# The same pieces in another order on every engine, with other steps of skew and other PSUM banks

## The edit

The set of pieces stays the same; nothing is computed in another way. The list of each engine is put in another order. Some pieces move to another step, so `s - 3` becomes `s - 4` for some; on TensorE and on the others the loop begins at another point of the cycle. On VectorE `top_second`, the last piece that `candidates` needs, now stands behind the last `expert_weights`, and between it and `pairs_first` stand `mean_d`, `largest` 2, `weighted` 0, `largest` 3 and `weighted` 1. On GpSimd `candidates` comes behind two `pair_sums` of its tile, where one stood ahead of it. The pieces that share M0, M1, B0 and PT are spread over them in another way, and every `freed` is rewritten to fit (one is shown). The two table loads of ScalarE write columns of their own in `unused`.

```diff
--- before.py
+++ after.py
@@ -113,7 +113,7 @@
         neghalf = sb("neghalf", [P, 2])
         neground = sb("neground", [P, 1])
         ones = sb("ones", [P, P])
-        unused = sb("unused", [P, 1])
+        unused = sb("unused", [P, 2])
 
         a_x = sb("a_x", [P, NX, P])
         a_ctx = sb("a_ctx", [P, NCTX, P])
@@ -191,14 +191,14 @@
         H = bank("H", 1024)
 
 
-        rows_a_at, proj_a_at, values_a_at = M1[:, 0:2 * P], M0[:, :], M1[:, 0:P]
-        weights_a_at, heads_a_at = (M1, M1, B0, M1), PT[:, 0:HEADS * VW]
-        out_rows_a_at, out_a_at = PT[:, 0:P], B0[:, 0:P]
-        rows_b_at, sim_at, ffn_at = B0[:, 0:P], M1[:, :], M1[:, 0:P]
-        rows_c_at, queries_c_at, keys_c_at, values_c_at = PT[:, 0:P], M1[:, 0:P], PT[:, 0:P], B0[:, 0:2 * P]
-        weights_c_at, heads_c_at = (M0, M1), M0[:, 0:HEADS * VW]
-        out_rows_c_at, out_c_at = M0[:, 0:P], M0[:, 0:P]
-        rows_d_at, product_d_at = M0[:, 0:P], B0[:, 0:P]
+        rows_a_at, proj_a_at, values_a_at = M1[:, 0:2 * P], B0[:, :], M0[:, 0:P]
+        weights_a_at, heads_a_at = (B0, M1, M1, B0), PT[:, 0:HEADS * VW]
+        out_rows_a_at, out_a_at = M0[:, 0:P], M1[:, 0:P]
+        rows_b_at, sim_at, ffn_at = PT[:, 0:P], B0[:, :], B0[:, 0:P]
+        rows_c_at, queries_c_at, keys_c_at, values_c_at = M0[:, 0:P], PT[:, 0:P], M0[:, 0:P], M1[:, 0:2 * P]
+        weights_c_at, heads_c_at = (PT, M1), B0[:, 0:HEADS * VW]
+        out_rows_c_at, out_c_at = B0[:, 0:P], M0[:, 0:P]
+        rows_d_at, product_d_at = M1[:, 0:P], B0[:, 0:P]
 
         names = """first_loaded rest_loaded tr_done tr_copied w_ready sim_done bo_done rq_ready rq_done setup_dve setup_pool
         x_in0 x_in1 x_in2 x_in3 ctx_in0 ctx_in1 stored0 stored1
@@ -299,13 +299,13 @@
             def rows_a(t):
                 pe.wait_ge(S["a_xn_ready"], t + 1)
                 pe.wait_ge(ctx_in[t % NCTX], 64 * (t // NCTX + 1))
-                freed(pe, ("c_qt_ready", 1, 1, t - 3), ("x2_ready", 1, 1, t - 3), ("a_ptcopy", GROUPS, 4, t - 1), ("a_vready", 1, 1, t - 1), ("c_ptcopy", 2, 2, t - 4), ("b_sim_ready", 1, 1, t - 2), ("xct_ready", 1, 1, t - 1))
+                freed(pe, ("c_v_ready", 1, 1, t - 2), ("x1_ready", 1, 1, t - 1), ("a_ptcopy", GROUPS, 3, t - 1), ("c_ptcopy", 2, 2, t - 4), ("d_yqt_ready", 1, 1, t - 6), ("xct_ready", 1, 1, t - 1))
                 pe.transpose(rows_a_at[:, 0:P], a_xn[:, t % 2, :], ident)
...
...
             for s in range(STEPS):
+                at(s - 2, scores, 1)
+                at(s - 4, experts, 7, (0,))
+                at(s - 2, weights, 1)
+                at(s - 4, experts, 7, (1,))
+                at(s - 2, weigh, 0)
+                at(s - 4, feed_forward)
+                at(s - 2, weigh, 1)
+                at(s - 2, weights, 2)
+                at(s - 3, hidden, 0)
+                at(s - 2, weights, 3)
+                at(s - 2, weigh, 2)
+                at(s - 2, weigh, 3)
+                at(s - 3, hidden, 1)
+                at(s - 2, output_rows_a)
+                at(s - 5, weigh_c, 0)
+                at(s - 2, output_a)
+                at(s - 3, experts, 0, (0,))
+                at(s - 4, rows_c)
+                at(s - 3, values_c)
+                at(s - 4, queries_c)
+                at(s - 5, weigh_c, 1)
+                at(s - 4, scores_c)
+                at(s - 5, output_rows_c)
+                at(s - 2, rows_b)
+                at(s - 3, experts, 0, (1,))
+                at(s - 2, similarities)
+                at(s - 1, rows_a)
+                at(s - 3, experts, 1)
+                at(s - 1, project_a)
                 at(s - 6, rows_d)
-                at(s - 1, rows_a)
-                at(s - 2, rows_b)
-                at(s - 3, experts, 1)
-                at(s - 2, similarities)
-                at(s - 1, project_a)
                 at(s - 3, experts, 2)
+                at(s - 1, values_a)
+                at(s - 3, experts, 3)
+                at(s - 3, experts, 4)
+                at(s - 5, output_c)
                 at(s - 4, weights_c, 0)
-                at(s - 3, values_c)
-                at(s - 3, keys_c)
-                at(s - 3, experts, 3)
+                at(s - 1, scores, 0)
+                at(s - 6, product_d)
+                at(s - 3, experts, 5)
+                at(s - 3, experts, 6)
                 at(s - 4, weights_c, 1)
-                at(s - 1, scores, 0)
-                at(s - 1, values_a)
-                at(s - 3, experts, 4)
-                at(s - 4, weigh_c, 0)
-                at(s - 3, experts, 5)
-                at(s - 4, weigh_c, 1)
                 at(s - 1, weights, 0)
-                at(s - 3, experts, 6)
-                at(s - 1, scores, 1)
-                at(s - 1, weights, 1)
-                at(s - 1, weigh, 0)
-                at(s - 3, experts, 7, (0,))
-                at(s - 1, weigh, 1)
-                at(s - 1, weights, 2)
-                at(s - 3, experts, 7, (1,))
-                at(s - 1, weights, 3)
-                at(s - 1, weigh, 2)
-                at(s - 6, product_d)
-                at(s - 3, feed_forward)
-                at(s - 1, weigh, 3)
-                at(s - 2, hidden, 0)
-                at(s - 1, output_rows_a)
-                at(s - 4, output_rows_c)
-                at(s - 1, output_a)
-                at(s - 2, hidden, 1)
-                at(s - 2, experts, 0, (0,))
-                at(s - 3, rows_c)
-                at(s - 4, output_c)
-                at(s - 3, queries_c)
-                at(s - 2, experts, 0, (1,))
-                at(s - 3, scores_c)
+                at(s - 2, keys_c)
 
         @block.scalar
         def _(act):
             act.wait_ge(S["setup_pool"], 4)
-            act.activation(unused[:, :], neghalf[:, 0:1], ACT.Exp)
+            act.activation(unused[:, 0:1], neghalf[:, 0:1], ACT.Exp)
             act.wait_ge(S["setup_dve"], 1)
 
             def copy(to, of):
...
@@ -536,7 +537,8 @@
                 return act.activation(to, src, ACT.Identity, bias=shift, scale=factor)
 
             def load_table(t, function):
-                act.activation(unused[:, :], neghalf[:, 0:1], function)
+                to = 0 if function == ACT.Exp else 1
+                act.activation(unused[:, to:to + 1], neghalf[:, 0:1], function)
 
             def normalise_a(t):
                 act.wait_ge(S["a_shift"], t + 1)
...
             for s in range(STEPS):
-                at(s - 4, normalise_c)
-                at(s - 3, gelu, 1)
-                at(s - 4, take_rows_c)
-                at(s - 4, take_queries_c)
-                at(s - 3, load_table, ACT.Exp)
-                at(s - 1, normalise_a)
-                at(s - 2, normalise_b)
-                at(s - 6, take_rows_d)
-                at(s - 1, take_rows_a)
-                at(s - 2, take_rows_b)
-                at(s - 4, exps_c, 0)
-                at(s - 2, take_similarities)
-                at(s - 4, exps_c, 1)
+                at(s - 1, take_values_a)
+                at(s - 1, spread_keys_a)
                 at(s - 4, take_weights_c, 0)
-                at(s - 1, spread_keys_a)
+                at(s - 1, exps, 0)
+                at(s - 1, exps, 1)
                 at(s - 4, take_weights_c, 1)
-                at(s - 3, spread_keys_c)
-                at(s - 1, take_values_a)
-                at(s - 2, strided_rows_c)
-                at(s - 1, exps, 0)
-                at(s - 5, normalise_d)
-                at(s - 3, take_values_c)
-                at(s - 1, exps, 1)
+                at(s - 1, strided_rows_c)
+                at(s - 2, spread_keys_c)
                 at(s - 1, take_weights, 0)
                 at(s - 1, take_weights, 1)
                 at(s - 1, exps, 2)
...
@@ -706,9 +693,24 @@
                 at(s - 1, take_weights, 2)
                 at(s - 1, take_weights, 3)
                 at(s - 2, load_table, ACT.Gelu)
+                at(s - 5, normalise_d)
+                at(s - 2, gelu, 0)
+                at(s - 2, gelu, 1)
                 at(s - 1, take_output_a)
+                at(s - 3, normalise_c)
+                at(s - 3, take_rows_c)
+                at(s - 3, take_queries_c)
+                at(s - 2, load_table, ACT.Exp)
+                at(s - 1, normalise_b)
+                at(s, normalise_a)
                 at(s - 4, take_output_c)
-                at(s - 2, gelu, 0)
+                at(s - 1, take_rows_b)
+                at(s - 2, take_values_c)
+                at(s - 1, take_similarities)
+                at(s, take_rows_a)
+                at(s - 3, exps_c, 0)
+                at(s - 5, take_rows_d)
+                at(s - 3, exps_c, 1)
 
         @block.gpsimd
         def _(pool):
...
             for s in range(STEPS):
-                at(s - 1, rotated_a)
-                at(s - 3, pair_sums, 6)
-                at(s - 3, pair_sums, 7)
-                at(s - 2, pair_sums, 0)
-                at(s - 2, candidates)
-                at(s - 2, pair_sums, 1)
-                at(s - 2, pair_sums, 2)
```

(129 more changed lines are left out.)

12 lines of the change are left out of this document (6 added, 6 removed).

## The computation

```python
x = x + xattn0(layernorm(x), ctx)   # A: 16 heads of 8, rope on q and k, softmax over 128 keys
x = x + ffn0(layernorm(x))          # B: product-key experts, below
x = x + xattn1(layernorm(x), ctx)   # C: 16 heads of 8, biases, keys strided by 1, 2, 4, 8
x = x + ffn1(layernorm(x))          # D: rows and weights rounded to int8, one 128x128 product

def ffn0(x):                        # 8 heads, 32 x 32 = 1024 experts, the best 16 of them each
    x_norm = x * rsqrt(mean(x * x) + eps) * norm_w
    q = (x_norm @ wq).reshape(B, T, 8, 2, 128)
    sim = einsum('bthpd,hkpd->pbthk', q, keys)
    s1, i1 = top_k(sim[0], 16);  s2, i2 = top_k(sim[1], 16)
    final_scores, pk = top_k(all pairs s1 + s2, 16)
    hidden = gelu(x_norm . expert_down[final_idx]) * relu(final_scores)
    return einsum('bthk,bthkd->btd', hidden, expert_up[final_idx])
```

## The kernel as it stood

| | |
|---|---|
| Time before, median of 3 runs | 1065.74 us (1064.03 to 1065.96) |
| Profiled execution: its time, its span | 1061.01 us, 1059.2 us |
| TensorE (PE) busy, share of the span | 969.0 us, 91% |
| VectorE (DVE) busy | 946.0 us, 89% |
| GpSimd (POOL) busy | 781.7 us, 74% |
| ScalarE (ACT) busy | 713.9 us, 67% |
| Mean granted TensorE clock | 0.945 of full speed |

### Its profile

How to read it: one execution, slowest core, us unless ns; L and a number is a source line. 1 busy time by engine, 2 the same in 40 slices (tenths; PEclk the granted TensorE clock), 3 DMA queues, 4 the chain that set the end, 5 groups by cost and what they waited for, 6 DMA issues and landing times.

```text
span 1059.2 us, 24564 instructions
## 1 busy us (share of the span) xinstructions
PE 969.0 (91%) x7049; PEld 802.0 (76%) x7049; DVE 946.0 (89%) x4669; ACT 713.9 (67%) x2306; POOL 781.7 (74%) x655
## 2 busy tenths in 40 slices
PE   5768999999999999999999999999999999999885
PEld 4547787887778788887778777887778788887673
DVE  3257899999999999999999999999999999999983
ACT  0334777777777777778777677778777777778542
POOL 0045688888888788888888788888888888888841
PEclk9557999999999999999999999999999999999885
DMA  4000000000000000000000000000000000000000
GB/s 139 6 6 6 7 6 2 5 9 10 10 8 9 8 7 4 9 9 9 9 9 9 10 6 4 9 8 10 9 9 9 9 6 5 9 2 4 4 3 10
DMA packets 20405, 11.21 MB, mean 11 GB/s; under 512 B 3889, under 2 KB 20017, under 8 KB 20145
## 3 DMA queue, kind: packets, MB, share of 16 engines
q1 hardware_dynamic: 20272, 9.65, 3.3%
HBM read 7.54 MB, written 2.10 MB: 9 GB/s over the span
## 4 chain that ended last, share of the span: by engine, by line
DVE 43%; PE 31%; issue 12%; POOL 8%; ACT 4%; SPq 1%; DMA 1%; DVEq 0%; POOLq 0%; ACTq 0%
DVE b_w L968 12%; PE PT L350 8%; DVE b_rest L927 7%; PE M L398 5%; POOL ab_r L734 4%; DVE b_top L921 4%; DVE b_top L933 4%; PE SC L326 4%; PE M L340 4%; DVE a_nmax L875 3%; PE H L388 3%; ACT a_p L571 3%; POOL b_sum L757 2%; DVE c_nmax L1006 2%; PE B L340 2%
## 5 line engine op out<-in xcount | busy, mean ns | idle before, releaser
L757 POOL TENSOR_TENSOR b_sum<-b_sim 128x1024 f32<-128x1024 f32 x256 | 483.6, 1909 | 51.5 <-DVE b_w L968 51.5
L968 DVE SCALAR_TENSOR_TENSOR b_w<-b_sum,b_thr 128x1024 f32<-128x1024 f32 x256 | 336.9, 1319 | 5.3 <-PE H L388 2.2
L388 PE MATMUL H<-const,b_w 128*128 128x128 f32 x2048 | 283.6, 278 | 3.7 <-DVE b_w L968 3.3
L388 PEld LDWEIGHTS H<-const,b_w 128*128 128x128 f32 x2048 | 241.6, 146 | 5.4 <-DVE b_w L968 4.7
L571 ACT ACTIVATE a_p<-SC,a_nmax 128x128 f32<-128x128 f32 x512 | 143.1, 384 | 39.2 <-DVE a_nmax L875 39.1
L734 POOL TENSOR_TENSOR ab_r<-ab_var,neghalf 128x2 f32<-128x2 f32 (+1 forms) x33 | 53.1, 1608 | 111.9 <-DVE ab_var L909 85.3
L350 PEld LDWEIGHTS PT<-a_v,a_pt 128*128 128x128 f32 x1024 | 130.6, 200 | 2.5 <-ACT a_pt L533 0.5
L350 PE MATMUL PT<-a_v,a_pt 128*128 128x9 f32 x1024 | 131.8, 257 | 0.0
L780 POOL TENSOR_TENSOR b_cand<-b_top 128x64 f32<-128x64 f32 (+5 forms) x224 | 120.0, 569 | 3.9 <-DVE b_top L933 3.9
L655 ACT ACTIVATE c_p<-SC,c_nmax 128x128 f32<-128x128 f32 (+3 forms) x512 | 111.4, 361 | 1.9 <-DVE c_nmax L1006 1.9
L533 ACT ACTIVATE a_pt<-M 128x512 f32<-128x512 f32 x96 | 57.8, 603 | 53.2 <-PE M L340 53.2
(11 more groups left out here) (161 smaller groups left out, 1983.4 us busy)
## 6 DMA issues: line engine op xcount, KB each, us to landing
a_x<-in_x_dram SPq DMA_DIRECT2D x32, 64.0 KB, 2.0
out_dram<-d_out SPq DMA_DIRECT2D x32, 64.0 KB, 1.8
raw<-in_L_ffn_wq_dram SPq DMA_DIRECT2D x1, 1024.0 KB, 5.2
a_ctx<-in_ctx_dram SPq DMA_DIRECT2D x64, 8.0 KB, 1.6
a_ctx<-in_ctx_dram SPq DMA_DIRECT2D x32, 32.0 KB, 2.0
raw<-n_L_ffn_expert_down_dram SPq DMA_DIRECT2D x1, 512.0 KB, 6.8
up_sb<-in_L_ffn_expert_up_dram SPq DMA_DIRECT2D x1, 512.0 KB, 5.5
a_ctx<-in_ctx_dram SPq DMA_DIRECT2D x32, 16.0 KB, 1.7
```

Of the source, the lines that this page charges most:

```text
L388: last = pe.matmul(H[:, c * P:(c + 1) * P], b_w[:, h % NW, c * P:(c + 1) * P], ident, start=(h == 0 and c % 4 == 0), stop=(h == EH - 1), i ...
L757: pool.tensor_tensor(b_sum[:, h % NS, :].rearrange("p (i j) -> p i j", j=NKEY), b_sim[:, t % 2, 2 * h, :].unsqueeze(2).to_broadcast([P, NK ...
L968: dve.scalar_tensor_tensor(b_w[:, h % NW, :], b_sum[:, h % NS, :], b_thr[:, t % 2, h:h + 1], b_sum[:, h % NS, :], ALU.is_ge, ALU.mult).the ...
```

## A guess before measuring

VectorE was taken to bound the kernel: 28.7 + 1.45 + 0.2 = 30.35 us a tile, 0.65 more, about 29 tiles giving 19 us; summed as 1065.7 + 18 = 1084 us. Forecast 1083 us, range 1068 to 1094.

## Measured

Slower: a run takes 17.2% more time than it did.

The kernel after took 1249.39 us (median of 4 runs, 1248.98 to 1252.35), against 1065.85 us for the kernel before on the same chip: a ratio of 1.172, with a 95% interval of 1.169 to 1.176. The prediction was slower, 1083 us; the loss is 184 us instead of 17.

A forecast was written before the change was run, and what follows sets the result against it.

The forecast's parts named there:

- VectorE has 28.7 us of work for a tile, in either order: Steady stretch: VectorE's share of a 29.70 us tile is 28.7 us of work, 1.0 us idle; the change takes none away.
- whether VectorE's time held something lost to GpSimd: Other side, steady stretch: new order closes time lost to GpSimd or gaps; tile 29.4 us, total 1057 us; faster 0.15.
- GpSimd's candidate additions take 3.81 us, so VectorE waits 1.45 us for them: Second maxima to candidates' maxima: 3.95 us needed, about 2.5 us of VectorE pieces between, so 1.45 us wait each tile.
- the sign: Whole kernel: slower, with chance 0.78, against same 0.07 and faster 0.15.
- The other waits are covered: Steady stretch: TensorE's and ScalarE's chains end about when VectorE comes to them; 0.2 us of other gaps a tile.
- Fill and drain change by no more than 8 us: Start and end of the kernel: long chains stay, no change given, within 8 us.

## Review

### Why the prediction was wrong

**The main cause.** The new order starts VectorE instructions just behind GpSimd instructions that lock them out of SBUF. Two of a tile's eight expert masks (`expert_weights`, two inputs in SBUF) began 0.02 to 0.07 us behind a 1.9 us pair sum (`pair_sums` on GpSimd) and took 2.9 us instead of 1.28; the rounding of block D (`rounded_d`) took 0.93 us instead of 0.22. Together that is 3.8 us of VectorE for each of 32 tiles. TensorE met gaps of 1.1 to 1.6 us behind those masks, its granted clock was at 0.50 (1.2 GHz) for 13.5 of 37 us in the tile read, and VectorE waited 2.3 us more in each tile. A tile took 36.2 us instead of 29.8, and 6.4 us for about 29 tiles make 186 us, where 184 were measured. With pair sums of 64 elements instead of 1024, which can't block long, the new order took 1067 us. With pair sums turned into memsets as long as they were, which read nothing from SBUF, and the rounding moved out from under them, it took 1083 us, and the old order with the same memsets 1057. That settles the cause for all but some 26 us, which stay with the new order itself.

**VectorE has 28.7 us of work for a tile, in either order.** The prediction took VectorE as the engine that bounds the kernel and added its waits to that work. VectorE was indeed the fuller engine. But the 28.7 us were taken as fixed, and this is the term that failed. The change took no instruction away and added none, yet VectorE's busy time rose to 32.9 us a tile, because an instruction's duration includes the time for which GpSimd locks it out. With the short pair sums it was 29 us again. The prediction did ask whether VectorE's time held something lost to GpSimd, but only as a gain for the new order.

**GpSimd's candidate additions take 3.81 us, so VectorE waits 1.45 us for them.** Wrong as well, and for the same reason. The 3.81 us had two masks lying over them, which held GpSimd up. In the new order the pieces over them (score maxima and gated products) have an input in PSUM, and the candidates took 1.82 us. VectorE didn't wait for them at all: they ended at 510.97 in the tile read, and VectorE came at 511.44, 2.4 us after its last piece for them, near the 2.5 us foreseen. The one cost that the forecast of a slower kernel was built on didn't arise, so that the sign was right is luck. (The sum also drops 1 us from 19 to 18 and another to the 1083 of the forecast, which changes nothing.)

**The other waits are covered.** They were by old durations, and stopped being so once masks took 2.9 us. VectorE's waits for TensorE and ScalarE grew from 0.1 us to 3.2 us for each tile (2.8 us in 20.1 tiles, 52.5 in 16.6). How much of that is the clock: 18 short transposes in TensorE's two gaps brought the clock from 0.84 to 0.94 in the steady stretch and the time from 1249 to 1198 us, in one run. So some 51 of 184 us went through those gaps and the clock. Which of the gaps brings the clock down isn't shown: in the tile read it fell before the gap behind the first of the two blocked masks.

**Fill and drain change by no more than 8 us.** That held. VectorE's first mask began at 81.8 us instead of 78.4, and from the end of the last one to the end of the span it was 31.7 us in both kernels. The other 188 of 191 us of span lie between.

**The warning that was there.** The profile before showed the lock without a name: GpSimd roots on one or two elements took 1.5 to 1.7 us where one beside no mask takes 0.55, and the seven short candidate additions lasted 3.8 us. The old order paid for the lock mostly on GpSimd, which had slack (74% busy). The new one pays on VectorE, which had none.

**What stays open.** The old order with 3.5 us of delay added on VectorE in each tile lost 9.2 us a tile, more than the new order lost: about 3.5 us were the delays, 0.9 us masks that now met GpSimd's additions, and 4.9 us waits. How much of these waits is the clock, which fell there to 0.81, wasn't measured. Nor was an order with full work found that avoids all the blocking: one with one GpSimd piece moved and a short one put in took 1212 us, as the block moved on to the next mask. And why the new order, with the blocking gone, still takes 26 us more than the old one was not tested; it waits about 1 us in each tile for ScalarE's copy of the similarities.

### What to carry to other kernels

When VectorE and GpSimd both work from SBUF, treat each pair of their instructions that can lock each other out as one shared resource: a duration read from a profile holds only for what ran beside it. Before moving pieces, look for instructions whose duration is several times that of their equals, and ask which engine pays for it now and which will after the change. Under a full VectorE, let GpSimd be the one that waits: here that cost little while its long additions began behind a mask and not just ahead of one (with memsets in their place the old order took 1057 us against 1064). Where a TensorE near its limit waits for such an instruction, count the clock as well.

### What the runs showed of the hardware

- A VectorE instruction may wait for more than one GpSimd instruction: the rounding took 3.73 us behind two memsets of 1.91 us that followed each other without a gap. Instructions next in VectorE's list began meanwhile, and ended with it. A mask waited for just one pair sum of the three in a row, 2.93 us.
- A memset of 1.91 us left two-input masks at 1.28 us, where an addition of 1.90 us made them 2.9 us.
- The granted clock fell to 0.50 in a tile where TensorE's longest gap was 1.1 us; ahead of the fall it had met gaps of 1.11 and 0.40 us. In the kernel before, with regular gaps of about 0.35 us at most, it stayed at 0.99.
- Eighteen useless transposes for each tile, put where TensorE waited, brought the steady stretch's clock from 0.84 to 0.94 and made the kernel 4% faster.
